# Cross-attention: probabilities split into high and low bf16 parts, then turned by a DMA transpose instead of TensorE; weight loads issued from ScalarE

## The chip, the cores and the metric

The kernel runs on the 8 cores of one Trainium2 chip, one program on every core and each core on its own part of the batch; the cores exchange nothing. The metric is the device time of the slowest core in microseconds. Each core has TensorE (matrix products, in the profile PE, with its weight loads as PEld), VectorE (DVE), ScalarE (ACT), GpSimd (POOL) and SyncE (SP). Matrix products write to PSUM, 8 banks of 512 fp32 numbers per partition; everything else is in SBUF.

## The reference

Two blocks of three layers each work on 32 sequences of 64 tokens, width 512; every core has 4 sequences (256 tokens, two tiles of 128). The change touches the cross-attention of both blocks, whose core is

```python
hidden = concatenate([context, latents], axis=1)        # 128 context tokens as the kernel takes them, then 64 latents
scores = einsum('bkgqd,bksd->bkgqs', q, k) * scale
attn = softmax(scores, axis=-1)
out = einsum('bkgqs,bksd->bkgqd', attn, v)
x = x + out.reshape(...) @ Wo
```

Block 0 has 16 query heads of width 96 and block 1 has 32 of width 128, both over 4 key-value heads. Each block then has a self-attention, and block 0 a feed-forward layer with experts, block 1 a ternary one.

## The kernel before, in words

**Precision.** Every fp32 matrix product is done in bf16 in three passes, high by high, high by low, low by high (`PASSES`, helper `product`, L1184). So every operand is split: its high part is its bf16 rounding (written by ACT for what comes out of PSUM), its low part the difference (DVE). Weights come by DMA as fp32 into one of three staging buffers (`stage`), are rounded by DVE or ACT in four pieces per chunk (L968, L857), and their low parts are subtracted by POOL (L816) or DVE (L971).

**Units.** A cross-attention is cut into units: one key-value head, one sequence, four query heads (256 rows, as two groups of 128 by 192 keys). Cross 0 has 16 units, cross 1 has 32. The steps of a unit are `s` (scores, PE, 6 matmuls), `sm` (negated maximum, DVE), `sx` (two exponentials with row sums, ACT), `n` (reciprocal and normalising, DVE), `t` (four fp32 transposes on PE into one PSUM bank), `te` (high part by ACT, low part by DVE, into `pT`), `p` (product with the values, PE), `pe` (split of the result, ACT and DVE). Beside them stand query projections `q` and output projections `o`, on PE too.

**Order.** One written list of steps (`STEPS0` for cross 0, `STEPS1` for cross 1) is gone through once per iteration; "s+3" in iteration n is the step of unit n+3. All engines go through the same list, each doing its own part in order, so an engine that waits holds back everything behind it in its own queue. The splits of weight chunks are sown into the list by `place_chunks`, from a table of PE times (`PE_TIME`).

**Loads.** SP does nothing but issue DMAs: input, constants, then all 43 weight chunks in order; ahead of each from the fourth on it waits until the splits of the chunk three before it are done, since they share a staging buffer.

## Time and profile before

| | |
|---|---|
| median of 3 runs | 524.19 us (522.81 to 547.79) |
| the profiled execution | 521.01 us, span 519.4 us on its slowest core |
| cores | 514.7 to 519.4 us |
| PE busy | 402.0 us, 77% |
| DVE busy | 351.7 us, 68% |
| ACT busy | 227.6 us, 44% |
| POOL busy | 213.2 us, 41% |
| DMA | 44.49 MB, mean 86 GB/s |

The profile is one execution on the slowest core. Matmuls are pipelined: a row gives a matmul from its start to its modelled end, so two rows behind each other overlap, and what a group of matmuls costs is read from the start of one group to the start of the next. "Idle before <- X" says what ended an engine's idle time. Landing is the time from the issue of a DMA until its data have arrived.

### The profile page before, as it was taken

How to read it: one execution, taken by the hardware profiler on the slowest of the kernel's cores; microseconds unless marked ns; L12 is line 12 of the kernel's file. 1: busy time of each engine (PE TensorE's matmuls, PEld its weight loads, DVE VectorE, ACT ScalarE, POOL GpSimd, SP SyncE). 2: the span in 40 equal slices, each digit the busy share in tenths (PEclk: the TensorE clock that was granted, in tenths of full speed). 3: DMA queues.
4: the chain of work that ended last, by engine and by line, in shares of the span. 5: the costliest groups of instructions: out<-in, count | busy, mean ns of one | idle time of the engine just before them, and what ended most of it. 6: DMA issues, size and time to landing. Idle time of an engine off the chain costs nothing.

```text
span 519.4 us, 11318 instructions; the slowest of 8 cores (514.7 to 519.4 us)
## 1 busy us (share of the span) xinstructions
PE 402.0 (77%) x3590; PEld 272.2 (52%) x3590; DVE 351.7 (68%) x776; ACT 227.6 (44%) x774; POOL 213.2 (41%) x194
## 2 busy tenths in 40 slices
PE   1777877978687846779679996898998997866572
PEld 1254655745376423566257675585775564544330
DVE  3555668768844675466757677788688666768863
ACT  2565745444036573231312564444444442179612
POOL 3334445355942231453428341355345333400941
PEclk9989979989877866899989999899999998997596
DMA  7472252225421022222213242043141402000001
GB/s 221 143 242 70 76 179 83 82 83 162 144 83 42 1 83 81 83 83 83 81 57 117 85 151 83 2 153 111 70 157 47 158 6 78 1 1 3 1 3 40
DMA packets 7705, 44.49 MB, mean 86 GB/s; under 512 B 992, under 2 KB 1120, under 8 KB 3424
## 3 DMA queue, kind: packets, MB, share of 16 engines
q1 hardware_dynamic: 7648, 43.77, 25.4%
q8 instruction: 31, 0.51, 0.4%
q14 instruction: 26, 0.21, 0.1%
HBM read 43.24 MB, written 0.52 MB: 84 GB/s over the span
## 4 chain that ended last, share of the span: by engine, by line
PE 42%; DVE 21%; ACT 16%; issue 15%; DMA 2%; POOL 2%; DVEq 1%; ACTq 0%; SPq 0%; POOLq 0%
PE banks L1184 36%; ACT area L927 3%; DVE ring L968 3%; ACT area L861 3%; DVE small L1009 3%; ACT area L868 2%; PE banks L1260 2%; DMA stage<-w_wk 2%; DVE area L1002 2%; DVE area L1027 2%; ACT area L873 1%; PE banks L1344 1%; DVE small L981 1%; DVE small L1095 1%; DVE area L1102 1%
## 5 line engine op out<-in xcount | busy, mean ns | idle before, releaser
L816 POOL TENSOR_TENSOR ring<-stage,ring 128x512 bf16<-128x512 f32 (+4 forms) x152 | 168.8, 1121 | 239.5 <-DVE ring L968 221.3
L1184 PE MATMUL banks<-xT,ring 128*128 128x256 bf16 (+1 forms) x1116 | 105.8, 255 | 13.7 <-DVE xT L1002 4.0
L1184 PEld LDWEIGHTS banks<-xT,ring 128*128 128x128 bf16 x1116 | 89.7, 102 | 26.9 <-issue 18.6
L1184 PE MATMUL banks<-ring,area 128*128 128x512 bf16 (+1 forms) x336 | 84.2, 400 | 3.1 <-DVE area L1002 2.8
L868 ACT ACTIVATE area<-banks,small 128x192 f32<-128x192 f32 x96 | 39.5, 416 | 87.9 <-DVE small L1009 87.9
L968 DVE CAST ring<-stage 128x512 bf16<-128x512 f32 (+4 forms) x132 | 71.9, 558 | 0.2
L1184 PEld LDWEIGHTS banks<-ring,area 128*128 128x128 bf16 (+1 forms) x336 | 33.8, 102 | 40.8 <-issue 12.1
L1002 DVE TENSOR_TENSOR area<-banks,area 128x256 bf16<-128x256 f32 (+4 forms) x76 | 33.6, 442 | 26.6 <-ACT area L861 26.3
L861 ACT ACTIVATE area<-banks 128x256 bf16<-128x256 f32 (+5 forms) x88 | 36.1, 410 | 32.0 <-PE banks L1184 24.3
L927 ACT ACTIVATE area<-banks,small 128x64 f32<-128x64 f32 x128 | 38.1, 337 | 9.2 <-DVE small L1095 9.1
L1260 PE MATMUL banks<-consts_sb,normed 128*128 128x128 f32 x192 | 30.3, 281 | 8.9 <-DVE normed L1023 8.7
L1027 DVE TENSOR_TENSOR area<-banks,area 128x512 bf16<-128x512 f32 x48 | 32.8, 684 | 5.8 <-ACT area L873 5.7
L1032 DVE TENSOR_TENSOR area<-banks,area 128x256 bf16<-128x256 f32 (+1 forms) x48 | 20.2, 420 | 22.0 <-ACT area L877 21.3
L1184 PE MATMUL banks<-area 96*128 96x192 bf16 (+1 forms) x192 | 24.9, 268 | 9.4 <-DVE area L1002 4.7
L873 ACT ACTIVATE area<-banks 128x512 bf16<-128x512 f32 x48 | 28.6, 597 | 7.1 <-PE banks L1260 6.1
L877 ACT ACTIVATE area<-banks 128x256 bf16<-128x256 f32 (+1 forms) x48 | 18.4, 382 | 28.3 <-PE banks L1184 27.8
L1260 PEld LDWEIGHTS banks<-consts_sb,normed 128*128 128x128 f32 x192 | 21.8, 142 | 15.1 <-issue 14.7
L927 ACT ACTIVATION_READ_ACCUMULATOR area<-banks,small 128x1 f32 x128 | 29.5, 230 | 0.0
L1022 DVE TENSOR_TENSOR normed<-area,small 128x256 f32<-128x256 f32 x48 | 21.8, 453 | 8.2 <-DVE small L1015 7.9
L1184 PEld LDWEIGHTS banks<-area 96*128 96x128 bf16 (+1 forms) x192 | 19.2, 114 | 15.3 <-issue 13.8
L1009 DVE TENSOR_REDUCE small<-banks 128x2 f32<-128x384 f32 x48 | 26.3, 547 | 1.3 <-PE banks L1184 1.3
L1344 PE MATMUL banks<-consts_sb,area 128*128 128x128 f32 x64 | 14.3, 365 | 15.7 <-DVE area L1102 15.1
(145 smaller groups left out, 605.0 us busy)
## 6 DMA issues: line engine op xcount, KB each, us to landing
stage<-w_wq SPq DMA_DIRECT2D x8, 1024.0 KB, 5.0
stage<-w_wo SPq DMA_DIRECT2D x8, 1024.0 KB, 5.0
stage<-w_wq SPq DMA_DIRECT2D x4, 768.0 KB, 7.8
stage<-w_wo SPq DMA_DIRECT2D x4, 768.0 KB, 5.2
stage<-w_a_wq SPq DMA_DIRECT2D x2, 1024.0 KB, 5.2
stage<-w_a_wo SPq DMA_DIRECT2D x2, 1024.0 KB, 5.5
stage<-w_up SPq DMA_DIRECT2D x2, 1024.0 KB, 6.0
stage<-w_down SPq DMA_DIRECT2D x2, 1024.0 KB, 4.7
```

The lines of the kernel that those rows point to most:

```text
L816: pool.tensor_tensor(split(j.c, LO, j.cols), staged(j.c, j.cols), split(j.c, HI, j.cols), ALU.subtract).then_inc(sm["lo_pool"], 1)
L861: ins = act.activation(dst, src, ACT.Copy, scale=j.c.scale if k in ("kc", "kl") else 1.0)
L868: ins = act.activation(probs[:, j.U % 2, i, :], score[j.U % 2][:, i * KEYS:(i + 1) * KEYS], ACT.Exp, bias=negmax[j.U % 2][:, i:i + 1], acc ...
L873: act.activation(pT[:, j.U % 2, HI, :], turn, ACT.Copy).then_inc(sm["t_hi"], 1)
L927: ins = act.activation(sc[:, j.A % SLOTS, i], group_scores(j)[:, i], ACT.Exp, bias=smax[:, j.A % SLOTS, i:i + 1], accum_out=ssum[:, j.A % ...
L968: dve.tensor_copy(split(j.c, HI, j.cols), staged(j.c, j.cols)).then_inc(sm["hi_dve"], 1)
L1002: ins = dve.tensor_tensor(lo, src, hi, ALU.subtract)
L1009: dve.tensor_reduce(negmax[j.U % 2], score[j.U % 2][:, 0:2 * KEYS].rearrange("p (i k) -> p i k", i=2), AX.X, ALU.max, negate=True).then_in ...
L1022: dve.tensor_tensor(main, probs[:, j.U % 2, :, 0:S], rinv[j.U % 2].unsqueeze(2).to_broadcast([P, 2, S]), ALU.mult)
L1027: dve.tensor_tensor(pT[:, j.U % 2, LO, :], turn, pT[:, j.U % 2, HI, :], ALU.subtract).then_inc(sm["t_free"], 1)
L1184: mm = pe.matmul(ps, stat(s), mov(m), start=first and n == 0, stop=last and n == 2, skip_group_check=True)
L1260: mm = pe.transpose(turn[:, n * P:(n + 1) * P], normed[:, j.U % 2, n * P:(n + 1) * P], identf)
```

## The change

A unit's probabilities are no longer normalised in fp32 and turned by PE. Step `n` keeps the reciprocal alone. A new step `h` makes the two bf16 parts ahead of the turn: ACT writes the high part of each group (2 instructions of 128x192, with the reciprocal as scale), DVE the low part (4 instructions, 128x128 and 128x64 for each group), both into `halves`, 128 x 6 x 128 bf16 in two buffers. SP then issues one DMA transpose of the six blocks into `pT`, which has three buffers now. Steps `t` and `te` are gone. Step `p` has 5 matmuls and not 6: the low part of the late values is a 64-row matmul, and one matmul of the late values' high part takes both parts of the late probabilities. So the late values' low part is written for half of the rows only (2 DVE instructions for a `vl` and not 4). `p` has two PSUM banks in turn, not two halves of one.

The order of the steps in an iteration changes to "n+2 s+3 sm+3 h+2 sx+3 ...". The 48 transposes stand alone in SP's queue. The first three weight loads stay on SP, the other 40 are issued by ACT, each as a step `load` in its list, 8 steps behind (or, if that comes first, ahead of its own first split) the last split of the chunk whose staging buffer it takes.

```diff
-STEPS0 = "t+1 te+1 s+3 sm+3 sx+3 n+2 q ev q ev o pe+1 p+1"
-STEPS1 = "t+1 s+3 ev te+1 sm+3 sx+3 n+2 q q ev o p+1 pe+1"
+STEPS0 = "n+2 s+3 sm+3 h+2 sx+3 q ev q ev o pe+1 p+1"
+STEPS1 = "n+2 s+3 ev sm+3 h+2 sx+3 q q ev o p+1 pe+1"
+TURNED = 3
+LOAD_LAG = 8
...
+    for n in range(STAGES_IN, len(names)):
+        c, gone = chunks[names[n]], chunks[names[n - STAGES_IN]]
+        free = max(i for i, j in enumerate(jobs) if j.kind == "split" and j.c is gone)
+        wanted = min(i for i, j in enumerate(jobs) if j.kind in ("split", "magnitudes") and j.c is c)
+        jobs.insert(min(free + LOAD_LAG, wanted), Job("load", c=c))
...
+        def issue_load(queue, c):
+
+            for done in split_done(loads[c.n - STAGES_IN]):
+                queue.wait_ge(*done)
+            queue.dma_start(staged(c), a[c.name]).then_inc(w_in[c.n % STAGES_IN], 16)
...
         @block.sync
-            for c in loads[5:]:
-                load(c)
+
+            for j in steps:
+                if j.kind == "h":
+                    sp.wait_ge(sm["p_ok"], j.U + 1)
+                    if j.U >= TURNED:
+                        sp.wait_ge(sm["pv_full"], j.U - TURNED + 1)
+                    sp.dma_start_transpose(pT[:, j.U % TURNED], halves[:, j.U % 2].rearrange("p n k -> p (n k)")).then_inc(p_turned[j.U % 2], 16)
...
         @block.scalar
+                elif k == "load":
+                    issue_load(act, j.c)
...
-                elif k == "te":
-                    act.wait_ge(sm["t_full"], j.U + 1)
-                    act.activation(pT[:, j.U % 2, HI, :], turn, ACT.Copy).then_inc(sm["t_hi"], 1)
+                elif k == "h":
+                    act.wait_ge(sm["rinv_ok"], j.U + 1)
+                    if j.U >= 2:
+
+                        act.wait_ge(p_turned[j.U % 2], 16 * (j.U // 2))
+                    for i in range(2):
+                        ins = act.activation(split_probs(j, i), probs[:, j.U % 2, i, :], ACT.Copy, scale=rinv[j.U % 2][:, i:i + 1])
+                    ins.then_inc(sm["p_hi"], 1)
...
         @block.vector
                 elif k == "n":
...
                     dve.wait_ge(sm["exp_ok"], j.U + 1)
                     dve.reciprocal(rinv[j.U % 2], rowsum[j.U % 2]).then_inc(sm["rinv_ok"], 1)
...
-                    dve.tensor_tensor(main, probs[:, j.U % 2, :, 0:S], rinv[j.U % 2].unsqueeze(2).to_broadcast([P, 2, S]), ALU.mult)
-                    ins = dve.tensor_tensor(late, probs[:, j.U % 2, :, S:KEYS], rinv[j.U % 2].unsqueeze(2).to_broadcast([P, 2, L]), ALU.mult)
+                elif k == "h":
+                    dve.wait_ge(sm["p_hi"], j.U + 1)
+                    for i in range(2):
+                        for late, keys in ((False, slice(0, S)), (True, slice(S, KEYS))):
+                            ins = dve.scalar_tensor_tensor(out=low_probs(j, i, late), in0=probs[:, j.U % 2, i, keys], scalar=rinv[j.U % 2][:, i:i + 1],
+                                                           in1=split_probs(j, i)[:, keys], op0=ALU.mult, op1=ALU.subtract)
                     ins.then_inc(sm["p_ok"], 1)
-                elif k == "te":
-                    dve.wait_ge(sm["t_hi"], j.U + 1)
-                    dve.tensor_tensor(pT[:, j.U % 2, LO, :], turn, pT[:, j.U % 2, HI, :], ALU.subtract).then_inc(sm["t_free"], 1)
...
         @block.tensor
-                elif k == "t":
-                    pe.wait_ge(sm["p_ok"], j.U + 1)
-                    if j.U >= 1:
-                        pe.wait_ge(sm["t_free"], j.U)
-                    for n in range(4):
-                        mm = pe.transpose(turn[:, n * P:(n + 1) * P], normed[:, j.U % 2, n * P:(n + 1) * P], identf)
-                    mm.then_inc(sm["t_full"], 1)
                 elif k == "p":
...
-                    pe.wait_ge(sm["t_free"], j.U + 1)
+                    pe.wait_ge(p_turned[j.U % 2], 16 * (j.U // 2 + 1))
...
-                    product(pv[0:hd, at:at + 4 * L], lambda s: values[c][:, s, j.b, heads], lambda s: pT[:, j.U % 2, s, 0:2 * P], True, False)
-
-                    mm = product(pv[0:hd, at:at + 4 * L], lambda s: late_values[c][:, s, j.b, heads], lambda s: pT[:, j.U % 2, s, 2 * P:4 * P], False, True)
+                    out = pv[j.U % 2][0:hd, 0:4 * L]
+                    for n, (s, block) in enumerate(((HI, 0), (HI, 2), (LO, 0))):
+                        pe.matmul(out, values[c][:, s, j.b, heads], turned_unit(j, block), start=n == 0, stop=False, skip_group_check=True)
+
+                    pe.matmul(out, late_values[c][:, HI, j.b, heads], turned_unit(j, 1), start=False, stop=False, skip_group_check=True)
+                    mm = pe.matmul(out, late_values[c][0:L, LO, j.b, heads], turned_unit(j, 1)[0:L], start=False, stop=True, skip_group_check=True)
                     mm.then_inc(sm["pv_full"], 1)
```

PE in the middle of cross 1, before: one iteration. The names are those of the destination bank and of the two operands; `consts_sb,normed` are the turns `t`, `k1T` the scores, `xT,ring` a query projection, `ring,area` an output projection, `v` and `vl` the step `p`.

```order
L1260 MATMUL banks<-consts_sb,normed 128x128 x4
L1184 MATMUL banks<-k1T,area 128x192 x6
L1184 MATMUL banks<-xT,ring 128x256 x12
L1184 MATMUL banks<-ring,area 128x512 x6
L1184 MATMUL banks<-area,v 128x256 x3
L1184 MATMUL banks<-area,vl 128x256 x3
```

And PE at the same place of the changed program:

```order
L1209 MATMUL banks<-k1T,area 128x192 x6
L1209 MATMUL banks<-xT,ring 128x256 x12
L1209 MATMUL banks<-ring,area 128x512 x6
L1289 MATMUL banks<-area,v 128x256 x3
L1291 MATMUL banks<-area,vl 128x256
L1292 MATMUL banks<-area,vl 128x256
```

The four turns are gone, and the late values have two matmuls for three; nothing else moved on PE.

DVE in the middle of cross 1, before: one iteration, from the low part of a turned unit to that of a result (L1027 is `te`, L1009 `sm`, L1022 and L1023 `n`, L968 a weight split, L1032 `pe`).

```order
L1027 TENSOR_TENSOR area<-banks,area 128x512
L1009 TENSOR_REDUCE small<-banks 128x2
L1015 RECIPROCAL small<-small 128x2
L1022 TENSOR_TENSOR normed<-area,small 128x256
L1023 TENSOR_TENSOR normed<-area,small 128x2x64
L968 CAST ring<-stage 128x512
L1032 TENSOR_TENSOR area<-banks,area 128x4x64
```

DVE in the changed program, a whole iteration in the same stage:

```order
L1045 RECIPROCAL small<-small 128x2
L1000 CAST ring<-stage 128x512
L1041 TENSOR_REDUCE small<-banks 128x2
L1050 SCALAR_TENSOR_TENSOR halves<-area,small,halves 128x128
L1050 SCALAR_TENSOR_TENSOR halves<-area,small,halves 128x64
L1050 SCALAR_TENSOR_TENSOR halves<-area,small,halves 128x128
L1050 SCALAR_TENSOR_TENSOR halves<-area,small,halves 128x64
```

Three instructions (L1027, L1022, L1023) gave way to four smaller ones, which stand behind the maximum of the next unit; the reciprocal moved to the head of the iteration.

ACT at the start of the changed program (L888 splits keys, L882 rounds weights; before, no DMA stood in this queue):

```order
L888 ACTIVATE area<-banks 96x4x128
L888 ACTIVATE area<-banks 32x4x128
L882 ACTIVATE ring<-stage 128x384
L888 ACTIVATE area<-banks 96x4x128
L888 ACTIVATE area<-banks 32x4x128
L775 DMA stage<-w_wv 128x1536
L775 DMA stage<-w_wq_3 128x1536
L882 ACTIVATE ring<-stage 128x384 x2
```

The loads of `wv` and of `wq_3`, which SP issued as soon as their buffers were free, now stand behind the second key block's split in ACT's queue.

## Rows read from the trace of the kernel before

**Rows 1.** Page, part 1: busy us (share of the span) and instructions of each engine
```profile
PE 402.0 (77%) x3590; PEld 272.2 (52%) x3590; DVE 351.7 (68%) x776; ACT 227.6 (44%) x774; POOL 213.2 (41%) x194
```
**Rows 2.** Windows: stretch, its us, busy us of PE, PEld, DVE, ACT, POOL, clock, DMA
```profile
49.00:132.00 83.00, 68.33 (x463) 47.60 (x464) 61.68 (x149) 41.23 (x125) 41.57 (x38) 0.92 0.33 106
282.00:445.00 163.00, 147.82 (x1077) 103.24 (x1075) 124.78 (x294) 71.82 (x228) 66.77 (x61) 0.98 0.26 91
340.00:360.00 20.00, 18.19 (x149) 13.79 (x148) 18.67 (x42) 8.78 (x30) 12.87 (x11) 1.00 0.41 152
360.00:380.00 20.00, 19.58 (x155) 14.55 (x153) 15.02 (x40) 9.44 (x32) 7.02 (x7) 1.00 0.30 107
```
**Rows 3.** Page, part 4: chain that ended last, shares by engine
```profile
PE 42%; DVE 21%; ACT 16%; issue 15%; DMA 2%; POOL 2%; DVEq 1%; ACTq 0%; SPq 0%; POOLq 0%
```
**Rows 4.** Timeline of PE in cross 1: start us, us, instruction and count
```profile
366.40 0.49 PE L1184 MATMUL banks<-area,v 128*128 128x256 bf16 x3
366.73 0.49 PE L1184 MATMUL banks<-area,vl 128*128 128x256 bf16 x3
367.05 0.60 PE L1260 MATMUL banks<-consts_sb,normed 128*128 128x128 f32 x4
367.49 0.66 PE L1184 MATMUL banks<-k1T,area 128*128 128x192 bf16 x6
367.98 2.75 PE L1184 MATMUL banks<-ring,area 128*128 128x512 bf16 x12
370.57 0.49 PE L1184 MATMUL banks<-area,v 128*128 128x256 bf16 x3
```
**Rows 5.** Waits, whole span: who waited for whom, us in total, times, longest
```profile
PE banks L1184 <- DVE area L1027: 10.0, 10, 2.6
PE banks L1260 <- DVE normed L1023: 8.7, 18, 1.8
PE banks L1184 <- DVE vl L1002: 2.7, 1, 2.7
```
**Rows 6.** Groups by line in 282:445: count, busy us, mean ns, idle before
```profile
L1027 DVE TENSOR_TENSOR area<-banks,area 128x512 bf16<-128x512 f32 x32 | 21.9, 685 | 4.4 <-ACT area L873 4.4
L1009 DVE TENSOR_REDUCE small<-banks 128x2 f32<-128x384 f32 x32 | 17.5, 546 | 0.0
L1022 DVE TENSOR_TENSOR normed<-area,small 128x256 f32<-128x256 f32 x32 | 14.1, 440 | 5.5 <-DVE small L1015 5.5
L1023 DVE TENSOR_TENSOR normed<-area,small 128x128 f32<-128x128 f32 x32 | 9.1, 284 | 0.0
L1032 DVE TENSOR_TENSOR area<-banks,area 128x256 bf16<-128x256 f32 x32 | 13.4, 420 | 15.0 <-ACT area L877 14.5 <-issue 0.3
L968 DVE CAST ring<-stage 128x512 bf16<-128x512 f32 (+1 forms) x60 | 38.0, 651 | 0.0
L868 ACT ACTIVATE area<-banks,small 128x192 f32<-128x192 f32 x64 | 26.3, 416 | 59.7 <-DVE small L1009 59.7
L873 ACT ACTIVATE area<-banks 128x512 bf16<-128x512 f32 x32 | 19.2, 598 | 4.5 <-PE banks L1260 3.8
L816 POOL TENSOR_TENSOR ring<-stage,ring 128x512 bf16<-128x512 f32 (+1 forms) x60 | 68.1, 1144 | 96.2 <-DVE ring L968 96.2
L1002 DVE TENSOR_TENSOR vl<-banks,vl 64x512 bf16<-64x512 f32 x4 | 2.8, 688 | 2.1 <-ACT vl L861 2.1
```
**Rows 7.** DMA issues: tile, queue, count, KB each, median us to landing
```profile
out_x<-X SPq DMA_DIRECT2D x2, 256.0 KB, 2.1
X<-x SPq DMA_DIRECT2D x2, 256.0 KB, 3.2
bqk_sb<-bqk SPq DMA_DIRECT2D x1, 4.0 KB, 8.1
stage<-w_wv SPq DMA_DIRECT2D x1, 768.0 KB, 5.5
```
**Rows 8.** Timeline of SP and ACT in the first 30 us
```profile
18.62 0.33 SPq L785 DMA_DIRECT2D stage<-w_wv  x1
...
22.85 1.20 ACT L861 ACTIVATE area<-banks 96x512 bf16<-96x512 f32 x2 [0.98 <-PE banks L1184]
...
27.16 0.94 ACT L857 ACTIVATE ring<-stage 128x384 bf16<-128x384 f32 x2
```
**Rows 9.** Waits of SP's queue, whole span
```profile
SPq L784 <- POOL ring L816: 373.8, 36, 19.9
```

More of the change, by code:

```diff
@@ L723, in build_program @@
         x_in = [sem(f"x_in{t}") for t in range(NT)]
+        p_turned = [sem(f"p_turned{i}") for i in range(2)]
         def hi_done(part):
@@ L779, in _ @@
         def _(sp):
-            def load(c):
-                if c.n >= STAGES_IN:
-                    for done in split_done(loads[c.n - STAGES_IN]):
-                        sp.wait_ge(*done)
-                sp.dma_start(staged(c), a[c.name]).then_inc(w_in[c.n % STAGES_IN], 16)
             for t in range(NT):
```

41 lines of the change are left out of this document (20 added, 21 removed).

## The prediction

> **What bounds the kernel now.** I read the busy shares first: PE is busy for 77% of the span, DVE for 68%, ACT and POOL for less than half [rows 1]. A share over the whole span says little about two stages, so I cut the span by the first and the last turn of each cross-attention. The stretch from 49 to 132 us is cross 0 (16 units, 5.2 us each), the one from 282 to 445 us is cross 1 (32 units, 163/32 = 5.1 us each). PE is busy for 68.3 of 83 us and for 147.8 of 163 us there [rows 2]: 82% and 91%. Within cross 1 it reaches 19.58 of 20 us (360 to 380), while from 340 to 360 us DVE is the fuller one, 18.67 of 20 [rows 2]. So in the stage that the change touches PE is the bound, with DVE close behind in places. The chain of work that ended last agrees: PE has 42% of it, DVE 21%, ACT 16% [rows 3]. Last I read the waits: 18.7 us of PE's idle time end with exactly what the change removes, 8.7 us before the turns (DVE's normalising, L1023) and 10.0 us before `p` (the low part of the turned unit, L1027) [rows 5].
>
> **What PE loses.** Matmuls overlap, so I take starts and not durations. The four turns start at 367.05 and the scores behind them at 367.49: 0.44 us a unit. In `p` the first three start at 366.40, the next three at 366.73: 0.11 us each, and one of six goes [rows 4]. That is 0.55 us a unit, and 48 x 0.55 = **26.4 us** over both stages. PE is the bound for most of them, so I count it all as time saved.
>
> **The waits that go.** The 18.7 us [rows 5] don't all come back, since PE will meet DVE or ACT a little later instead. Between nothing and all of it I take half, **9.4 us**. The late values' low part halves as well, and with it the one wait of 2.7 us for it [rows 5]: **1.4 us**.
>
> **DVE.** It loses L1027, L1022 and L1023, 685 + 440 + 284 = 1409 ns a unit [rows 6]. It gains four instructions. From 128x256 to 128x128 the same kind falls by 156 ns, so 64 columns are worth 78 ns and a 128x64 costs an estimated 206: 2 x (284 + 206) = 980 ns. So DVE saves 0.43 us a unit, some 20.6 us in all, plus two of four `vl` instructions at 688 ns on four occasions (5.5 us). In cross 1 its 124.8 us become about 108 of some 142 that remain (76%). It stays below PE, and I count nothing for it.
>
> **ACT.** It loses 598 ns (L873) and gains two instructions of 128x192. The nearest row is the exponential of that size, 416 ns [rows 6], so at most 0.83 us and an added 0.23 us a unit or 11 us in all. ACT is idle for more than half of each of the two stages [rows 2], much of that ahead of the exponentials (59.7 us in cross 1, [rows 6]); what hides the addition is the wait for `sm`. I count nothing. The 40 loads are another matter. An issue takes 0.33 us on its queue [rows 8], 13.2 us in all. With ACT on 16% of the chain [rows 3] that is **2.1 us** on the path.
>
> **The start.** SP issued the load of `wv` at 18.62. In ACT's queue it stands behind the second key split, which ended at 24.05 (22.85 + 1.20), and it needs 5.5 us to land [rows 7, 8]: 29.6. ACT rounds its first piece at 27.63, the second of the two at 27.16 [rows 8]. So **1.9 us** are lost, since the key split that PE waits for is queued behind it.
>
> **The DMA transpose.** No row shows one, and it is the term on which everything hangs. It moves 128 x 768 bf16, 192 KB. The nearest rows are the DMAs of 256 KB, which land in 2.1 us (store) and 3.2 us (load) [rows 7]. From above, six blocks that went one after another, each at the 2.1 us of the quickest landing, would take 12.6 us. I take 4 us: the size speaks for the lower end, but every 2-byte element lands away from its neighbour, and weight loads are under way for a quarter to a third of the time [rows 2]. How much of this is hidden follows from the order. Low parts of unit n+2 are made in iteration n behind `s+3` and `sm+3`, and `p` of that unit ends iteration n+1. So two iterations must hold `s` (0.66), `sm` (0.55), the low parts (0.98), two other DVE instructions (420 + 651 ns, 1.07), the landing T and `p` (0.55): 2I = 3.81 + T [rows 4, 6]. At the forecast's 4.4 us an iteration (163 us less 17.6 of PE's work and some 3 of waits, over 32) it holds T up to 5.0 us, at today's 5.1 us up to **6.4 us**. With T = 4 nothing is seen in the steady part. At a stage's end the iterations are short. A 128x512 matmul of an output projection costs 0.216 us ((370.57 - 367.98)/12, [rows 4]). Between the last `h` of cross 1 and its `p` stand one `p` (0.55), nine such matmuls (1.94) and one turn of a tile (0.44), 2.9 us, against 0.98 + 4 us: 2.1 us of wait. At the end of cross 0 it is one `p` and 18 of them, 4.4 us: 0.5. Together **2.6 us**.
>
> A rule bears on T. The Trainium skill (DMA: Bandwidth & Descriptors, Latency and other measured facts and Anatomy of one DMA) has 261 GB/s for a transpose and some 2.0 us fixed, so an estimated 2.8 us here, which would leave the sum as it is but for 1.7 us less at the two stages' ends. No row of this trace shows it.
>
> **The sum.** -26.4 - 9.4 - 1.4 + 2.1 + 1.9 + 2.6 = -30.6 us, against the profiled execution's 521.0: 490.4. The lower two of the runs shown are 522.81 and 524.19, so a median stands some 2.5 us above that execution: **493 us**. The likeliest case's own range is 478 (26.4 + 18.7 + 2.7 us saved and only the start's 1.9 paid) to 504 (26.4 saved, none of the waits, and 6.6 paid).
>
> **Rival 1, slower: the transposes land too late.** By the sum of two iterations each microsecond of T beyond 6.4 stretches all 48 by half of it. A small DMA that queued behind a weight load landed in 8.1 us [rows 7]. With T = 8.1 an iteration is 5.95 us: 0.85 x 32 + 0.75 x 16 = 39 us more, no PE time is saved, and the kernel takes 521 + 39 + 2.5 = **563 us**. At 12.6 us it would be 8.2 an iteration and 670. Against it speak the two landings of 256 KB, 2.1 and 3.2 us; for it that not one row shows a transpose, and that loads share the DMA engines. It decides from T = 6.4 on. Chance 0.24. One page speaks for this side: the Trainium skill (VectorE: DVE Perf Modes, The three transpose paths) has 1309 ns for a DMA transpose of one 128x128 block against 390 ns on TensorE, so six in turn would be an estimated 7.9 us and the kernel some 557.
>
> **Rival 2, no change that can be measured: ACT is held up by the loads.** SP now waits in sum 373.8 us for POOL ahead of 36 loads [rows 9], at no cost, since nothing is queued behind. ACT comes 8 steps later, by which POOL should be done. If it isn't, ACT stands still for about one POOL instruction, 1.14 us [rows 6], at each of 40 loads: 46 us of ACT, behind which splits and exponentials are queued, that PE waits for. With half of it on the path the gain shrinks by 23 us, to **516 us**. Against it: POOL is idle for half of each stage. Chance 0.14.
>
> **Rival 3: DVE becomes the bound.** It was so from 340 to 360 us already [rows 2]. Where it is, an iteration gains 0.43 us and not 0.55, and the PE waits stay: -20.6 - 1.4 + 6.6 = -15.4, or **508 us**. For it speaks that the low parts are now four instructions right ahead of the splits; against it the 76% worked out above. Chance 0.17; with 0.45 left for the forecast.
>
> **How the numbers follow.** Faster by over 2% means below some 513.7. The forecast and rival 3 lie there: 0.62. Rival 2 lies within 2%: 0.14. Rival 1 is slower: 0.24. Two per cent is about what a measurement of this kernel can tell from no change. The range is 478 to 550: it takes in the forecast, rivals 2 and 3, and rival 1 up to T = 7.5 us (iterations of 5.65 us, 25 us more); about 0.16 lie above and 0.03 below.
>
> **What would show it.** The groups by line: no L1260, `p` with starts 0.11 us apart and five of them. PE's busy time in cross 1 falls by about 17 us, and its share stays above 90%. The landing of the transposes in the list of DMA issues, about 4 us; the forecast falls if it is above 6.4, and then PE waits before L1289 for a DMA in nearly every unit. ACT's loads: idle time ahead of L775 for POOL, small by the forecast, over 20 us by rival 2. If DVE is above 90% in cross 1, rival 3 was right.

## The result, and the profile after

The changed kernel takes 551.69 us in the median (548.59 to 553.64), the kernel before 523.97 beside it: a ratio of 1.0528, with a 95% interval of 1.0464 to 1.0592. It is slower by 28 us where I had forecast 31 faster. Some runs of a kernel fall into a slower state, in which the cores of one die show a lower granted clock; a ratio compares the other runs alone, and so is not always the quotient of the two medians. The profiled execution has a span of 551.3 us on its slowest core (534.4 to 551.3 over the cores).

The page of the changed kernel, busy shares and the chain of work that ended last (against [rows 1] and [rows 3]):

```profile
PE 404.9 (73%) x3350; PEld 254.3 (46%) x3350; DVE 341.9 (62%) x816; ACT 238.4 (43%) x822; POOL 214.7 (39%) x193
...
PE 37%; DVE 20%; DMA 13%; issue 13%; ACT 13%; POOL 2%; ACTq 1%; DVEq 1%; SPq 0%; POOLq 0%
```

PE has 240 instructions fewer and is busy 2.9 us longer: what is left of its work runs at a lower clock. On the chain the DMA went from 2% to 13%. The windows of the changed kernel, columns as in [rows 2]; the second is cross 1 from its first score to its last unit:

```profile
57.00:140.00 83.00, 63.35 (x349) 37.94 (x350) 53.45 (x149) 38.41 (x122) 39.98 (x34) 0.79 0.52 131
292.00:470.00 178.00, 139.89 (x873) 85.89 (x872) 113.41 (x317) 77.40 (x257) 63.73 (x57) 0.89 0.52 116
354.00:360.00 6.00, 6.00 (x34) 4.44 (x34) 4.01 (x12) 2.76 (x9) 2.67 (x3) 0.56 0.12 24
360.00:366.00 6.00, 6.00 (x51) 4.37 (x49) 4.73 (x12) 3.14 (x10) 3.10 (x3) 1.00 0.59 200
```

PE is busy for 79% of cross 1, 91% in [rows 2], and its granted clock fell there from 0.98 to 0.89. No engine is nearer to its limit than before: the kernel waits. The waits of the whole span (waiter, releaser, us in total, times, longest), which replace [rows 5]:

```profile
ACT area L909 <- PE banks L1292: 74.4, 35, 7.7
DVE area L1057 <- ACT area L909: 62.4, 28, 7.5
ACT halves L904 <- DVE small L1045: 48.7, 45, 2.8
PE banks L1289 <- DMA area<-halves: 47.6, 22, 5.8
PE banks L1209 <- DVE area L1034: 17.0, 11, 5.9
```

PE waits 47.6 us before `p` (L1289) for the transpose; ACT and DVE, which evacuate the product of `p`, wait behind it. The transposes themselves, by their line and in the list of issues of the stretch from 340 to 355 us:

```profile
DMA to landing us min/median/max: 2.7/2.8/9.8
...
stage<-w_wo ACTq DMA_DIRECT2D x1, 1024.0 KB, 9.0
area<-halves SPq DMA_TRANSPOSE x3, 6.5
```

The median transpose needs 2.8 us, the slowest 9.8. That one is in the timeline of PE (start us, us, instruction, count, idle time before it and its releaser):

```profile
344.29 3.42 PE L1209 MATMUL banks<-xT,ring 128*128 128x256 bf16 x24
353.16 0.80 PE L1289 MATMUL banks<-area,v 128*128 128x256 bf16 x3 [5.45 <-DMA area<-halves]
353.76 0.42 PE L1291 MATMUL banks<-area,vl 128*128 128x256 bf16 x1
354.11 0.39 PE L1292 MATMUL banks<-area,vl 64*128 64x256 bf16 x1
354.43 1.14 PE L1209 MATMUL banks<-k1T,area 128*128 128x192 bf16 x6
355.36 4.68 PE L1209 MATMUL banks<-xT,ring 128*128 128x256 bf16 x24
```

The transpose was issued at 343.03 and a weight load by ACT at 343.59:

```profile
343.03 1.20 SPq L822 DMA_TRANSPOSE area<-halves  x1
...
343.59 0.36 ACTq L775 DMA_DIRECT2D stage<-w_wo  x1
```

PE stood still for 5.45 us, and then ran at a granted clock of 0.56, near the lower of its two levels (1.2 GHz): 24 matmuls of a query projection took 4.68 us. At 360 us the clock was 1.00 again. So this late transpose cost twice, first as a wait and then as slow matmuls.

Each transpose's issue, landing and `p`, paired up unit by unit on the slowest core: 17 of 48 land after more than 4 us (a weight load is in flight for these), and the waits before `p` behind them sum to 32 us. But 10 waits, 17.1 us, stand before a `p` whose transpose landed within 4 us, most of them in the ordinary 2.8. The other seven cores show both kinds too: 16.4 to 26.4 us behind late landings, 16.4 to 20.6 behind the others.

Lengths by stage, worked out from all eight cores' traces (mean over the cores, us; a cross stage runs from its first score to its last evacuated unit). This is a calculation of mine, not a view of the profile, and the experiments are read with it. Two executions of the same steps differ too: cross 0 is the same program in e2 and e7 (100.5 and 97.4 us) and in the change and e1 (99.5 and 101.8), so some 3 us of cross 0 tell nothing.

```
                            start  cross 0  between  cross 1  rest   span
before                       40.2     91.3    150.5    155.1  79.4  516.5
the change                   41.3     99.5    152.2    166.0  81.3  540.2
e1  thin loads               41.0    101.8    151.1    151.6  81.0  526.5
e2  one iteration more       40.4    100.5    149.3    146.9  80.6  517.9
e3  before, loads on ACT     40.8     94.8    150.3    154.9  79.3  520.1
e4  plain copy               40.4    100.6    151.2    159.1  80.8  532.1
e7  e2 with thin loads       40.7     97.4    149.2    144.6  80.9  512.8
e8  loads in four pieces     45.8    108.3    151.3    168.8  79.8  554.0
e9  split turned by PE       40.5     99.6    151.8    156.3  79.7  528.0
e11 e2 + earlier reciprocal  41.0     97.0    149.8    144.7  80.3  512.7
e13 reciprocal alone         40.8    100.5    152.2    164.9  80.4  538.7
e15 e11, thin casts          40.7     97.8    150.1    133.1  80.2  501.8
e16 before, thin casts       40.4     91.6    150.8    144.3  79.7  506.8
e17 e11, high part later     41.2    110.9    148.7    144.5  80.5  525.9
e18 e11, later still         41.1    105.8    149.8    145.1  80.9  522.7
```

The change lost 8 us in cross 0 and 11 in cross 1 on the mean core, and 22 in cross 1 on the slowest (177.5 us), which sets the time.

### The profile page after: what moved, and what is told of

Its sections match the earlier page's. It is cut to its first block, busy times and chain, and to the rows that moved or that the text cites. A ratio compares the mean times of both kernels' runs of the same rounds, so it can differ in the third digit from the quotient of the medians.

```text
span 551.3 us, 10922 instructions; the slowest of 8 cores (534.4 to 551.3 us)
## 1 busy us (share of the span) xinstructions
PE 404.9 (73%) x3350; PEld 254.3 (46%) x3350; DVE 341.9 (62%) x816; ACT 238.4 (43%) x822; POOL 214.7 (39%) x193
## 4 chain that ended last, share of the span: by engine, by line
PE 37%; DVE 20%; DMA 13%; issue 13%; ACT 13%; POOL 2%; ACTq 1%; DVEq 1%; SPq 0%; POOLq 0%
PE banks L1209 28%; DMA area<-halves 11%; DVE halves L1050 4%; DVE ring L1000 3%; ACT halves L904 2%; PE banks L1289 2%; ACT area L959 2%; DMA stage<-w_wk 2%; ACT area L888 2%; DVE area L1034 2%; PE banks L1365 1%; POOL ring L841 1%; PE banks L1292 1%; ACT area L909 1%; ACT ring L882 1%
## 5 line engine op out<-in xcount | busy, mean ns | idle before, releaser
L1209 PE MATMUL banks<-xT,ring 128*128 128x256 bf16 (+1 forms) x1116 | 114.1, 266 | 10.5 <-DVE xT L1034 4.8
L1209 PEld LDWEIGHTS banks<-xT,ring 128*128 128x128 bf16 x1116 | 94.8, 107 | 26.6 <-issue 15.0
L1209 PE MATMUL banks<-ring,area 128*128 128x512 bf16 (+1 forms) x336 | 93.3, 432 | 3.4 <-DVE area L1034 2.8
L1050 DVE SCALAR_TENSOR_TENSOR halves<-area,small,halves 128x128 bf16<-128x128 f32 x192 | 62.4, 384 | 20.0 <-ACT halves L904 20.0
L904 ACT ACTIVATE halves<-area,small 128x192 bf16<-128x192 f32 x96 | 38.4, 447 | 50.2 <-DVE small L1045 48.7
L1057 DVE TENSOR_TENSOR area<-banks,area 128x256 bf16<-128x256 f32 (+1 forms) x48 | 20.2, 420 | 62.6 <-ACT area L909 62.4
L909 ACT ACTIVATE area<-banks 128x256 bf16<-128x256 f32 (+1 forms) x48 | 18.4, 383 | 74.6 <-PE banks L1292 74.4
L888 ACT ACTIVATE area<-banks 128x256 bf16<-128x256 f32 (+5 forms) x88 | 36.1, 410 | 32.9 <-PE banks L1209 24.3
L1289 PE MATMUL banks<-area,v 128*128 128x256 bf16 x96 | 17.5, 297 | 35.5 <-DMA area<-halves 35.5
L1034 DVE TENSOR_TENSOR area<-banks,area 128x256 bf16<-128x256 f32 (+4 forms) x72 | 31.2, 433 | 18.1 <-ACT area L888 17.5
L1289 PEld LDWEIGHTS banks<-area,v 128*128 128x128 bf16 x96 | 8.7, 102 | 45.5 <-issue 42.2
L1209 PE MATMUL banks<-k1T,area 128*128 128x192 bf16 x192 | 24.7, 273 | 1.0 <-DVE area L1034 1.0
L1209 PE MATMUL banks<-area 96*128 96x192 bf16 x96 | 12.6, 277 | 10.2 <-DVE area L1034 10.2
L1229 PE MATMUL banks<-consts_sb,xn 128*128 128x128 f32 x40 | 7.9, 338 | 16.2 <-DMA consts_sb<-consts 7.7
```

What stands on the lines that cost most here:

```text
L888: ins = act.activation(dst, src, ACT.Copy, scale=j.c.scale if k in ("kc", "kl") else 1.0)
L904: ins = act.activation(split_probs(j, i), probs[:, j.U % 2, i, :], ACT.Copy, scale=rinv[j.U % 2][:, i:i + 1])
L909: act.activation(atts[j.c][0:hd, j.kv % 2, HI, 4 * j.half:4 * j.half + 4, j.b * L:(j.b + 1) * L], pv[j.U % 2][0:hd, 0:4 * L].rearrange("p ...
L1034: ins = dve.tensor_tensor(lo, src, hi, ALU.subtract)
L1050: ins = dve.scalar_tensor_tensor(out=low_probs(j, i, late), in0=probs[:, j.U % 2, i, keys], scalar=rinv[j.U % 2][:, i:i + 1], in1=split_pr ...
L1209: mm = pe.matmul(ps, stat(s), mov(m), start=first and n == 0, stop=last and n == 2, skip_group_check=True)
```

## The experiments

Theory A: the transposes land late beside a weight load, and PE's pauses and the lower clock behind them are the loss. Theory B looks to the chain that leads to a transpose: in e1 and e2 that it is too long even for 2.8 us of landing, in e9 that the split itself slows the loop. Theories C and D, later, are on why the removed work of PE brings so little once nothing is late. By C the order of the steps makes ACT and DVE wait for each other. By D the order does not matter; the work that is left and the clock set the time.

### Are the transposes late, and why?

**e1** leaves seven eighths of the columns out of the loads of cross 1 and later (the weights' numbers are wrong there; all matmuls are done):

```diff
-            queue.dma_start(staged(c), a[c.name]).then_inc(w_in[c.n % STAGES_IN], 16)
+            cols = slice(0, c.k * c.m // (8 if c.n >= 28 else 1))
+            queue.dma_start(staged(c, cols), a[c.name][:, cols]).then_inc(w_in[c.n % STAGES_IN], 16)
```

> The changed kernel, but each weight chunk from the 29th on (all that are fetched during cross 1) brings one eighth of its columns; the rest of the staging buffer keeps old numbers. Nothing else differs, so in cross 1 the transposes have the DMA engines to themselves. Theory A (transposes in flight beside a weight load land late, and PE's stalls cost clock on top): every landing in cross 1 is 2.7 to 2.9 us, PE's waits for transposes there fall from 35 us to under 12, the clock there is back above 0.95, and the kernel takes 515 to 530 us. Theory B (2.8 us is already too long, since the chain from one product through its split, the next high and low parts and the transpose is longer than two iterations): landings fall as well, but waits stay above 25 us and the time above 540.

It takes 529.67 us, a ratio of 1.0119 (1.005 to 1.0187); the profiled execution is the slowest of its four, 535.94 us. Cross 1 went from 166.0 to 151.6 on the mean core: its weight loads made 14 us of it, some 22 of the time, and with them away the stage is 3.5 us shorter than before. PE still waits before `p` (L1290 here) for the transpose:

```profile
PE banks L1290: 32.7, 19
...
DMA to landing us min/median/max: 2.7/2.8/7.2
```

In cross 1 alone nearly all transposes land in 2.8 us now (4.9 the slowest), and yet 15.2 us in 12 waits are for them, where theory A had under 12 and theory B over 25. Over the eight cores the waits in cross 1 behind late landings fell from 18.5 us to 1.0 on the mean, and those behind ordinary ones rose from 11.0 to 17.4. So both theories hold a part: the loads make most of the loss of cross 1, and the room is too small even without them.

**e2** keeps the loads and gives every transpose one iteration more:

```diff
-STEPS0 = "n+2 s+3 sm+3 h+2 sx+3 q ev q ev o pe+1 p+1"
-STEPS1 = "n+2 s+3 ev sm+3 h+2 sx+3 q q ev o p+1 pe+1"
+STEPS0 = "n+2 s+3 sm+3 h+2 sx+3 q ev q ev o pe p"
+STEPS1 = "n+2 s+3 ev sm+3 h+2 sx+3 q q ev o p pe"
```

Seven output projections of cross 1 move by an iteration with it, so that none is asked for before its product is there. The later runs with this room have the same.

> The changed kernel with the product p one iteration later (p and pe of unit n and not n+1 in iteration n; seven output projections of cross 1 moved by one iteration so that no product is waited for before it is issued). The transposes have three iterations and not two. Loads are as they were. Theory A: contention stays, so landings still reach 6 to 10 us, but most of them are covered: PE's waits for transposes fall below 15 us in all, time 495 to 515. Theory B: the same direction, since the chain has one iteration more; the two differ in e1. If both are wrong and ACT or DVE is the bound, nothing changes (545 to 555).

523.47 us, 1.0011 (0.9978 to 1.0043): the loss is gone, and so is any gain. Landings take as long as 7.4 us, yet PE waits for them 2.0 us in all; ACT waits 15.0 us for them, since `halves` comes free later. The stages say more than the sum: cross 1 is 19 us shorter than in the change and 8 shorter than before, while cross 0 stays 9 us longer than before. The time is above the 495 to 515 us that I had expected. Two waits of PE and DVE have grown (17.0 and 20.0 us in the change), the first to 20.6 us in cross 0 alone:

```profile
PE banks L1209 <- DVE area L1034: 35.7, 19, 5.5
DVE halves L1050 <- ACT halves L904: 26.8, 33, 3.2
```

**e7** is e2 with the thin loads of e1.

> e2 and e1 together: product one iteration later, and one eighth of the columns of every weight chunk from the 29th on. Theory A says that contention matters through the transposes alone; those are covered in e2 (waits for them 2 us), so this takes the time of e2 within 3 us (520 to 526). If loads cost in another way (bandwidth that PE, DVE or ACT miss), it is 10 us or more faster than e2.

521.06 us, 0.9977 (0.9953 to 1.0001), 2.4 us under e2, as expected. In cross 1 the loads cost 14 us where the transpose has two iterations (e1) and 2 where it has three (146.9 us in e2, 144.6 in e7). So they matter where a transpose has no room.

**e4** replaces the transpose by a plain copy of the same bytes (so the probabilities are not turned):

```diff
-                    sp.dma_start_transpose(pT[:, j.U % TURNED], halves[:, j.U % 2].rearrange("p n k -> p (n k)")).then_inc(p_turned[j.U % 2], 16)
+                    sp.dma_start(pT[:, j.U % TURNED], halves[:, j.U % 2]).then_inc(p_turned[j.U % 2], 16)
```

> The changed kernel with each DMA transpose replaced by a plain DMA copy of the same 192 KB (rows of 1536 bytes, so 128 large packets and not 768 of 256 bytes); the probabilities are then not turned, so the output is another. Theory A in the form that small packets lose against the 8 KB packets of a weight load: the copy lands in 2 to 2.5 us alone and in less than 5 beside a load, waits halve, 520 to 535 us. If it is the shared bandwidth alone, whatever the packet: landings beside a load stay at 5 to 10 us and the time at 540 to 552.

A single run, 541.66 us. The copy lands in 2.2 us (median) against 2.8, but in as much as 6.3 beside loads, and PE waits 32.3 us for it. So the tail is not one of transposing; a plain copy has it too when a 1 MB load shares the DMA engines. The packets suggest how, as an estimate: a load's 8 KB packets take 0.31 us each (median), 128 to a MB over 16 engines are 8 on each, so some 2.5 us of load can lie ahead or between. The 9.8 us case is more than that. 744 of 768 packets of the transpose had started by 346.5 us, and 15 packets of the load, started at 345.2 to 345.8, took 3.9 to 4.5 us each. The same unit's transpose took 11.4 us on core 3 and 8.8 on core 6, where no packet of the load took over 2.7. What held them isn't shown.

**e8** cuts each load into four DMAs, five steps apart.

> The changed kernel, loads as in e6 (four DMAs a chunk, 5 steps apart), product and order as in the change. Theory A: the longest landing falls from 6 to 11 us to under 5, the waits for transposes by a third, and the time to 530 to 545 us. If contention is only a matter of bytes, landings above 4 us get more frequent and shorter, and the time stays within 545 to 556.

557.87 us, 1.0687 (1.0647 to 1.0727), worse than the change and above both ranges expected. The median landing rose to 3.1 us, the longest is 9.4, and the slowest core waits 40.4 us for them, where it was 47.6:

```profile
PE banks L1292 <- DMA area<-halves: 40.4, 18, 5.5
```

Over the eight cores PE's idle time before `p` is 47 us in the mean against 41, all of the increase in cross 0. So spreading a load doesn't remove the tail, and late transposes are at most part of what made it worse: of 13.8 us on the mean core 4.5 lie ahead of cross 0, 8.8 in cross 0 and 2.8 in cross 1. The first 4.5 are a weight that comes in four pieces: the last quarter of `wv`, all of which the change issues by 22.5 us, is issued at 27.79, and ACT stands 5.5 us for it. ACT's issues have grown from 40 (13.5 us) to 160 (56.3 us), and their price in cross 0 is the untested rival for the rest.

**e9** keeps the split, the loads on ACT and the five matmuls, and turns on PE (six bf16 transposes a unit, copied out by ACT and DVE):

```diff
+                elif k == "t":
+                    pe.wait_ge(sm["p_ok"], j.U + 1)
...
+                    for n in range(6):
+                        mm = pe.transpose(turn[:, n * P // 2:(n + 1) * P // 2].bitcast(BF16), halves[:, j.U % 2, n], identb)
+                    mm.then_inc(sm["t_full"], 1)
```

> The change's split, its five matmuls per unit, its loads from ScalarE and its order of p are kept. Only the turning goes back to TensorE: six bf16 transposes per unit into one bank, copied out by ScalarE and VectorE, three blocks each. Theory A (the lateness of the DMA transposes costs the change its time; 47.6 us of TensorE's waits on the slowest core, and the half clock after them): 515 to 530 us, no wait of p for a DMA, cross 1 in 150 to 158 us. Theory B (the split itself, with its longer chain of reciprocal, high part, low part, and its added ScalarE and VectorE work, is what slows the loop): 540 us or more, with TensorE waiting for VectorE's low part at the transposes.

532.1 us, 1.0135 (1.0061 to 1.0209), just above the upper end of theory A's 515 to 530 and 20 us faster than the change, although PE has 48 x 6 transposes more to do. Cross 1 is 156.3, as before (155.1). Its window has the high clock again:

```profile
294.00:450.00 156.00, 135.64 (x1046) 91.04 (x1059) 116.10 (x346) 90.91 (x289) 64.36 (x57) 0.99 0.26 92
```

So for cross 1 the DMA transposes and their lateness are the loss. Theory B has a share too: cross 0 takes 99.6 us in e9, as in the change, and 91.3 before. PE now stands ahead of the turns for DVE's low part, as theory B said, 15.1 us of it in cross 0; ahead of the turns of before it was 8.7 in all [rows 5]:

```profile
PE banks L1287 <- DVE halves L1048: 28.1, 27, 4.9
```

**e13** moves only the reciprocal, from the head of an iteration to the end of the one before ("n+3" behind the first `ev` in STEPS0, behind the last in STEPS1), and leaves the room of the transpose in iterations as it is.

> The changed kernel with nothing but the reciprocal moved from the head of an iteration to the end of the one before; the transposes have as many iterations of room as in the change. Theory A (the transpose is late because its chain, from the exponential to the issue, plus up to 9.8 us of flight, doesn't fit): the chain gets about 1 us shorter per two iterations, so TensorE's 47.6 us of waits fall to 25 to 40 and the kernel takes 535 to 545 us, still over 2% slower than before. If the chain's length doesn't matter and contention alone decides: 548 us or more.

547.82 us, 1.0438 (1.0332 to 1.0545), 4 us under the change by the medians and 1.5 on the mean core, which the interval does not tell from nothing. I had expected 535 to 545. The chain from a `p` to the issue that waits behind it did get shorter, from 4.1 us at its least to 3.3, and PE's wait for the transposes, 47.3 us in 23 waits, is what it was. A chain shorter by one small step is not enough; it takes the iteration.

### What do the loads on ScalarE cost?

**e3** is the kernel before, with its 40 loads issued from ACT's row by the change's rule.

> The kernel before with one part of the change alone: 40 loads issued by ACT at the same distance of 8 steps, turns still on PE. By the sum in the prediction 2.1 us for the issues and 1.9 us at the start: 526 to 530 us. By the rival that ACT is held up by POOL: 535 or more. If loads on ACT cost nothing, 524.

526.36 us, 1.0058 (1.0008 to 1.0107), some 3 us, and by the table they lie in cross 0 (94.8 against 91.3), as far as a difference of 3 us there can be read. That is within the 526 to 530 expected. Rival 2 of the prediction, 23 us, was not there.

### Why does the removed work bring so little?

**e5** puts `h` behind the exponentials in e2 and the low parts behind the evacuations ("s+3 sm+3 n+2 sx+3 h+2 q ev q ev l+2 o pe p"); **e6** is e5 with each load in four pieces.

> e2 (product one iteration later) with the list of steps written so that ACT and DVE do not wait for each other's newest result: s+3, sm+3, n+2, sx+3, then the high parts on ACT, then projections and their splits, and only then the low parts on DVE and the transpose. In e2 DVE stood 26.8 us before L1050 for ACT's high parts and PE 35.7 us for the low part of a projection (L1034). Theory C (what e2 did not give back is lost in this exchange and in the clock behind it): DVE's wait before the low parts is under 5 us, PE's wait for L1034 is back to 13 to 18 us, 500 to 512 us. Theory D (the rest is lost because PE has less work and so a lower clock, whatever the order): waits fall, clock and time stay, 518 to 525.

> e5 with every one of the 40 loads issued as four DMAs of a quarter of the columns each, 5 steps apart, on ACT. 120 issues more at 0.33 us are 40 us more on ACT's queue. If a transpose is late because a load of 1 MB occupies the engines for 3 to 4 us at a stretch, no landing is above 5 us here. Time: as e5 or up to 4 us better if transposes still matter there; 5 to 10 us worse if ACT's issues are on the path.

560.38 us, 1.0736 (1.0697 to 1.0775), and 568.67 us, 1.0906 (1.0863 to 1.0948). Both are far worse, and far from what I had expected. In e5 ACT stands at the exponentials, with the evacuations behind them:

```profile
ACT area L895 <- DVE small L1041: 117.1, 48, 4.4
DVE area L1034 <- ACT area L888: 58.9, 39, 3.9
PE banks L1209 <- DVE area L1034: 45.6, 19, 8.2
```

With `h` ahead of them, the exponentials wait little for the maximum (8.6 us in cross 1 of the change), since ACT works on the high parts meanwhile. The place that I took for the fault was the better one.

**e10** moves only the low part of e2 (DVE) and the transpose behind an `ev`; **e11** makes only the reciprocal of e2 earlier; **e12** does both. Shown for cross 1 against e2; STEPS0 changes alike.

```diff
-STEPS1 = "n+2 s+3 ev sm+3 h+2 sx+3 q q ev o p pe"       (e2)
+STEPS1 = "n+2 s+3 ev sm+3 h+2 sx+3 q q ev l+2 o p pe"   (e10)
+STEPS1 = "s+3 ev sm+3 h+2 sx+3 q q ev n+3 o p pe"       (e11)
```

> The kernel with one more iteration of room for the transpose (e2_lag, 523.5 us), with VectorE's low part of the probabilities, and the transpose behind it, moved from the head of the iteration to behind the first ev. Theory C (VectorE's wait for ScalarE's high part, 26.8 us in e2_lag, holds up the projections' low parts for which TensorE waits 35.7 us): that wait falls under 10 us, TensorE's to under 25, the kernel to 505 to 515 us. Theory D (the waits follow from elsewhere: VectorE's work, the weight casts, a lower clock): 519 to 528 us.

> e2_lag with the reciprocal one iteration earlier at the end of VectorE's row, so that ScalarE's high part at the head of an iteration finds it done. Theory C: ScalarE's wait for the reciprocal (44.6 us in e2_lag) is mostly gone, the low parts of the projections come earlier, 508 to 518 us. Theory D: 519 to 528 us, with the same idle time moved to ScalarE's exponentials.

> Both moves at once on e2_lag. Theory C: the lowest of these, 500 to 512 us, and faster than the kernel before. Theory D: 518 to 528 us, no better than either alone.

e10 takes 546.16 us, 1.0388 (1.0303 to 1.0473): `h` (L904) now waits 29.1 us for its buffer (15.0 in e2), which the later transpose gives back later. e12 is the same, 545.8 us, 1.0383 (1.03 to 1.0466). e11 takes 520.95 us, 0.9894 (0.9847 to 0.9942), the fastest that computes the whole. The kernel before had a median of 529.27 in that comparison (e9 to e12), 527.82 in that of e13 to e16 and 522.5 to 524.0 in the other four, so the gain of e11 over it may be nearer 0.5% than 1%, and its gain over e2 is 2.5 us. In e11 the wait for the reciprocal fell from 44.6 to 16.6 us, and PE's wait for the projections' low parts did not move; in the kernel before it is 13.3 us in 13 waits:

```profile
PE banks L1209 <- DVE area L1034: 34.8, 19, 5.9
ACT area L895 <- DVE small L1041: 34.4, 31, 2.5
ACT halves L904 <- DVE small L1045: 16.6, 24, 1.3
```

**e14** is e11 with the exponentials behind an evacuation. This it does in cross 0 alone: in cross 1 they move only past a `q`, which is PE's, and ACT and DVE run the same instructions in the same order as in e11.

> e11_lag_rec_earlier with the exponentials of an iteration behind its first evacuation of a projection, so that ScalarE no longer stands at an exponential (34.4 us there, for VectorE's maximum) with the evacuation behind it. Theory C (the order in ScalarE's row delays the low parts for which TensorE waits 34.8 us): 508 to 517 us, TensorE's wait for the low parts under 25 us. Theory D (the order does not matter, the casts and the lower clock do): 518 to 525 us.

522.2 us, 0.9927 (0.9877 to 0.9978), with the same wait of PE (35.8 us in 20). Theory C, that an order in the rows cures it, fell for each order that I tried; in cross 1 those are e5, e10, e11 and e12, and ACT's evacuations ahead of its exponentials were not tried there.

**e15** and **e16** split only a quarter of the weight columns from cross 1 on, in e11 and in the kernel before (the matmuls then read old numbers, which are wrong).

> e11_lag_rec_earlier in which the weights of cross stage 1 and of all later stages are split over a quarter of their columns only (the rest of the ring keeps old numbers, so the output is wrong there; loads and matmuls are all done). If the casts between the projections' parts hold TensorE up (VectorE's row is full), cross 1 falls from about 146 us to 130 us or less and the kernel to 500 us or less; if TensorE's own work and clock set the pace, 510 to 520 us.

> The same cut of the casts in the kernel before: the control for e15. The kernel before keeps TensorE busy for 141 of the 156 us of cross 1 and is expected to gain little, 508 to 520 us. If it gains as much as e15, the casts are no particular bound of the kernel with DMA transposes.

510.81 us, 0.9729 (0.9636 to 0.9822), and 514.77 us, 0.9777 (0.9672 to 0.9883). Cross 1 shortens by 11.6 us in e11 and by 10.8 in the kernel before. So the casts slow both alike, and are no bound of the new loop alone. It also says that PE was not the only bound of cross 1 before: with all of PE's work left in, the stage shortens by 7%.

**e17** and **e18** move the split of cross 0 in e11 behind the exponentials, and behind the first evacuation too.

> e11_lag_rec_earlier with one move in cross 0 only: the split's steps of an iteration behind its exponentials, not ahead. If the place of the high and low parts ahead of the exponentials is what cross 0 loses by, cross 0 falls from 97 us (mean of the cores) to 93 or less and the kernel to 512 to 518 us. If it is their sheer work and the loads on ScalarE, cross 0 stays at 96 to 100 us and the kernel at 519 to 524. Cross 1 is unchanged, 145 to 149 us.

> As e17_high_after_exp, but the split's steps of cross 0 stand behind the first evacuation of a projection as well, so that nothing new stands ahead of what TensorE waits for. If the place matters, this is the lowest in cross 0 (92 us or less) unless the transposes now come late for p (waits of p for a DMA of over 8 us in cross 0 would show that); if not, 96 to 100 us as before.

533.57 us, 1.016 (1.0104 to 1.0216), and 526.32 us, 1.0084 (1.0052 to 1.0116), outside what I had expected of either. Cross 0 grew to 110.9 and 105.8 us. The head of the row is again the best of the places, so its place is not what cross 0 loses by.

What the windows of e11 show, over cross 0 and cross 1:

```profile
41.00:140.00 99.00, 75.50 (x438) 45.25 (x435) 66.76 (x172) 50.27 (x154) 48.74 (x44) 0.84 0.60 142
290.00:439.00 149.00, 127.90 (x877) 80.32 (x875) 118.88 (x317) 75.54 (x258) 64.80 (x57) 0.97 0.60 139
```

In cross 1 PE is busy for 127.9 us, 13 less than before over its 156 us, and some of that is gained: 144.7 us on the mean core against 155.1. DVE is busy for 80% of the window. In cross 0 PE waits 20.1 us in six waits for DVE's low parts of the projections (9.0 in six before), its clock is 0.84 (0.93 before), and the stage takes 97.0 against 91.3 us. So about half of the wait that is left, and all of the time lost, lie in cross 0; in cross 1 it is 9.9 us in nine waits.

## Why the prediction was wrong

**The step that failed** is the room of the transpose: "two iterations must hold ... 2I = 3.81 + T", and so "it holds T up to 5.0 us". With T = 4 nothing was to be seen in the steady part; PE waited 47.6 us. Giving the transpose one iteration more took the kernel from 551.69 to 523.47 us (e2). The sign that I had named for it, landings above 6.4 us and a wait in nearly every unit, did not come: the median is 2.8 us, with 22 waits in 48 units. Three things were wrong in the step.

- The chain was made of other steps. From the start of one `p` over its evacuation by ACT (L909) and DVE (L1057), the reciprocal (L1045), the high parts (L904) and the low parts (L1050) to the issue it measures 4.1 to 4.7 us where nothing else holds it up, and `p` starts 0.35 us after the landing: 4.4 to 5.1 us besides T, against 3.81. I had left out ACT's evacuation, the reciprocal and the high parts, and counted the scores, the maximum and a cast, which are not on it. One pass in cross 1, 4.10 us from `p` to the issue:

```profile
430.25 0.49 PE L1289 MATMUL banks<-area,v 128*128 128x256 bf16 x3 [1.95 <-DMA area<-halves]
431.18 0.38 ACT L909 ACTIVATE area<-banks 128x256 bf16<-128x256 f32 x1 [2.81 <-PE banks L1292]
431.67 0.42 DVE L1057 TENSOR_TENSOR area<-banks,area 128x256 bf16<-128x256 f32 x1 [2.06 <-ACT area L909]
432.01 0.15 DVE L1045 RECIPROCAL small<-small 128x2 f32<-128x2 f32 x1
432.31 0.80 ACT L904 ACTIVATE halves<-area,small 128x192 bf16<-128x192 f32 x2 [0.75 <-DVE small L1045]
433.21 1.00 DVE L1050 SCALAR_TENSOR_TENSOR halves<-area,small,halves 128x128 bf16<-128x128 f32 x4 [0.32 <-ACT halves L904]
434.35 1.20 SPq L822 DMA_TRANSPOSE area<-halves  x1
```

- It was an equation for the mean. By its own form, with the longer chain, iterations of the forecast's 4.4 us still hold T up to some 4 us. But iterations are unlike, and 10 waits on the slowest core stood behind transposes that landed within 4 us. My reading, which no run tests, is that little work of PE lay between, and that what one unit waits is not returned by the next that has room to spare.
- T was taken as one number, 4 us. Its mean is 3.9, but it is 2.8 alone and up to 9.8 beside a load, and the waits come from this upper part as from the short room.

The Trainium skill (DMA: Bandwidth & Descriptors, Latency and other measured facts) led me to an estimate of 2.8 us for the transfer by itself, and this trace agrees: the median is 2.8. The Trainium skill (VectorE: DVE Perf Modes, The three transpose paths), by whose 1309 ns a block six blocks in turn came to an estimated 7.9 us, is not borne out for six blocks in one DMA.

**PE loses 0.55 us a unit.** 0.44 was right, the turns are gone. The 0.11 for one matmul was wrong, with the wrong sign. One `p` in cross 1 after, in the timeline of PE:

```profile
359.88 0.49 PE L1289 MATMUL banks<-area,v 128*128 128x256 bf16 x3
360.21 0.27 PE L1291 MATMUL banks<-area,vl 128*128 128x256 bf16 x1
360.41 0.28 PE L1292 MATMUL banks<-area,vl 64*128 64x256 bf16 x1
360.62 0.59 PE L1209 MATMUL banks<-k1T,area 128*128 128x192 bf16 x5
```

Five matmuls take 0.74 us from start to start, and six took 0.65 [rows 4]. The matmul ahead of the 64-row one and the 64-row one itself occupy 0.20 us each, not 0.11. That leaves 0.44 - 0.09 = 0.35 us a unit, an estimated 17 us of the 26.4. In cross 1 it is 0.35 x 32 = 11 us, and with the room given that stage is 8 us (e2) and 10 us (e11) shorter than before.

**The waits that go.** The 18.7 us, of which I had counted half, went with their instructions. Others came in their place: 47.6 us for the transposes, and for the projections' low parts (L1034) 17.0 us and not 13.3.

**DVE saves 0.43 us a unit.** It saves nothing. The four instructions average 373 ns in cross 1 (470 for a 128x128, 275 for a 128x64), 1.49 us a unit against the 1.41 removed and the 0.98 estimated:

```profile
L1050 DVE SCALAR_TENSOR_TENSOR halves<-area,small,halves 128x128 bf16<-128x128 f32 x64 | 30.1, 470 | 9.8 <-ACT halves L904 9.8
L1050 DVE SCALAR_TENSOR_TENSOR halves<-area,small,halves 128x64 bf16<-128x64 f32 x64 | 17.6, 275 | 0.0
```

It was not counted in the sum, but the chain that leads to the transpose has these four in it.

**ACT.** The high parts take 447 ns each and not 416, which is near enough. The loads were priced at 2.1 us and cost some 3 (e3), the start included. **The start.** The forecast of 1.9 us was too much: the first score of cross 0 came 1.1 us later on the mean core and earlier on the slowest (39.8 against 40.3).

**Missing from the sum.** First the clock: it fell to 0.89 in cross 1, with the low stretches behind PE's pauses, which no term held. Second cross 0, which is 8 us longer with the split even when PE turns it (e9). Up to 3.5 us of these come with the loads on ACT (e3), if so small a difference can be read. The rest stays with the split also when PE turns: in e9 PE waits 15.1 us in cross 0 for its low parts, and the clock over the stage is 0.87 (0.93 before). Which part of the exchange between ACT and DVE does it, no run isolates.

**The rivals.** Rival 1 was what happened, in kind: late transposes beside a load. Its evidence, the 8.1 us of [rows 7], was a DMA behind a load in one queue, and here the two stand in different queues. Its size, 563 us, was 11 too high, and that it came so near is partly luck: it let all 48 be late when 17 are, and had nothing for the clock or for what the split costs in cross 0. By my formula it decided from T = 6.4 on; in the trace PE already waits behind transposes of 2.8. Rival 2 fell with e3. Rival 3 was not the state of the changed kernel (DVE is busy for 113.4 of 178 us in cross 1). In e2 and e11, with nothing late, PE waits for DVE's low parts and DVE is busy for some 80% of cross 1, which is short of the 90% that I had named as its sign.

**What stays open:** the reason why PE still waits some 35 us for the projections' low parts once nothing is late, 20 of them in cross 0. The casts lengthen cross 1 in both kernels alike (e15, e16), and no order that I tried removes the wait (e5, e10, e11, e12, and e14 in cross 0). A kernel that keeps the turns of before in cross 0 and has e11's order in cross 1 was not tried; nor was another queue for the loads.

## What to carry to other kernels

Work that is moved off a busy engine onto a DMA becomes latency: give it room in the order for its slowest landing beside the other traffic, not for its median, and count every step of the chain that leads to the next issue, evacuations included. Check the room at the iteration with the least other work. And price a pause of TensorE twice where the granted clock falls behind it, as idle time and as slower matmuls.

## What the runs showed of the hardware

- One DMA transpose of six 128x128 bf16 blocks lands in 2.75 to 2.78 us with no weight load in flight (14 of 48), a plain copy of the same 192 KB in 2.13 to 2.15 (17 of 48, e4). Of the 34 transposes that met a load on another queue 17 landed within 3.6 us, the others took 4.1 to 9.8; the plain copies that did took up to 6.3.
- Issuing a transpose occupies SP's queue for 1.2 us, where the plain copy of the same bytes took 0.46 (e4) and a weight load 0.33 [rows 8].
- In `p` a 64-row matmul and the 128-row one ahead of it take 0.20 us each where 128-row matmuls in a row are 0.11 apart, so five matmuls with such a pair took longer than six without.
- After 5.45 us of idle time TensorE ran for some 6 us at a granted clock of 0.56, with 4.68 us for 24 matmuls of a projection. In e9, at 0.99, the same 24 took 2.78:

```profile
382.23 2.78 PE L1210 MATMUL banks<-xT,ring 128*128 128x256 bf16 x24
```
